# Sums over the target's edges on GpSimd, behind ScalarE copies from PSUM, with one-hots stored in 8 bits

### Which function is being tuned?

```python
logits = jnp.sum(q[dst] * k_j, axis=-1) / np.sqrt(C)
m = jax.ops.segment_max(logits, dst, num_segments=n)
ex = jnp.exp(logits - m[dst])
denom = jax.ops.segment_sum(ex, dst, num_segments=n)
alpha = ex / denom[dst]
agg = jax.ops.segment_sum(alpha[..., None] * v_j, dst, num_segments=n)
```

### What was edited?

`aggregate`: VectorE no longer adds and no longer reads tile numbers. ScalarE copies the 4 results of a step from PSUM to one of two buffers in SBUF (`send`), two steps behind its one-hots, and GpSimd adds them, one instruction for each column, to the same two arrays. TensorE's step k waits for ScalarE's copy of the step that used the same PSUM banks before; VectorE's build of step k+1 waits for TensorE's step k-1. The stored one-hots are 8-bit integers: in the first `scores` ScalarE converts them (`bytes_of`) and SyncE stores them from there, and `aggregate` loads 128 KB of them in a step.

```diff
@@ -148,7 +148,7 @@
         d_msg = nc_dram("tab_msg", [NPAD * TYPES, 2 * D])
         d_spill = nc_dram("spill", [G, P, C, D])
         d_attr = nc_dram("attr", [G, P, C, ED])
-        d_hot = nc_dram("hot", [G, P, C, P], BF16)
+        d_hot = nc_dram("hot", [G, P, C, P], U8)
 
 
         X = sb("x", [P, NT, D])
@@ -191,6 +191,8 @@
                 n *= s
             if dt in (BF16, U16):
                 v = buf[0:parts, at:at + (n + 1) // 2].bitcast(dt)[:, 0:n]
+            elif dt == U8:
+                v = buf[0:parts, at:at + (n + 3) // 4].bitcast(dt)[:, 0:n]
             else:
                 v = buf[0:parts, at:at + n]
                 if dt != F32:
@@ -970,6 +972,7 @@
         IDX = over(XT, T * U * (2 * D + ED), [T, U], U32)
         OH = over(FW, 0, [2, U, P])
         OH16 = over(FW, 0, [2, U, P], BF16)
+        OHB = over(FW, 512, [2, U, P], U8)
         OHT = over(FW, 1024, [2, U, P])
         ATT = over(FW, 2048, [2, U, P], F32, ED)
         SUM = over(FW, 3072, [2, U, D])
@@ -1022,6 +1025,7 @@
             landed = 16 * U
             s_attr = [sem(f"{tag}_attr{k}") for k in range(T)]
             s_hot, s_gate3 = [sem(f"{tag}_hot{b}") for b in range(2)], sem(tag + "_gate3")
+            s_byte = sem(tag + "_byte")
             ops = {"mha": 3, "rules": 6, "gatv2": 4}[kind]
 
             def turned(b):
@@ -1058,7 +1062,7 @@
                             b = k % 2
                             dve.wait_ge(s_ohT.sem, i * T + k + 1)
                             if mha:
-                                dve.wait_ge(s_hot[b].sem, i * (T // 2 * 16) + (k // 2 * 16 + 16))
+                                dve.wait_ge(s_byte.sem, i * T + k + 1)
                             one_hot(dve, OH16[:, b, :, :], dl, i * C + (k + 2) * U).then_inc(s_oh.sem, 1)
                             dve.wait_ge(s_land[k].sem, i * landed + (s_land[k].n + landed))
                             dve.wait_ge(s_q.sem, i * T + k + 1)
@@ -1156,6 +1160,9 @@
                     def copy_one_hots(b):
                         act.activation(OHT[:, b, :, :], turned(b), ACT.Copy).then_inc(s_ohc.sem, 1)
 
+                    def bytes_of(b):
+                        act.activation(OHB[:, b, :, :], OH16[:, b, :, :], ACT.Copy).then_inc(s_byte.sem, 1)
+
                     def load_attrs(i, k):
                         act.dma_start(RING2[:, k, :, :], d_attr[bass.ds(i, 1), :, k * U:(k + 1) * U, :]
                                       .rearrange("g p c d -> (g p) c d")).then_inc(s_attr[k].sem, 16)
@@ -1175,6 +1182,9 @@
                             act.wait_ge(s_ohT.sem, i * T + k + 3)
                             act.wait_ge(s_q.sem, i * T + k + 1)
                             copy_one_hots(b)
+                            if mha and (left > 1 or k < T - 2):
+                                act.wait_ge(s_hot[b].sem, i * (T // 2 * 16) + (k // 2 * 16 + 16))
+                                bytes_of(b)
 
                     if mha:
                         for k in range(T):
@@ -1182,6 +1192,8 @@
                     for b in range(2):
                         act.wait_ge(s_ohT.sem, b + 1)
                         copy_one_hots(b)
+                        if mha:
+                            bytes_of(b)
                     if mha:
                         copy_attrs(0, 1)
                         load_attrs(1, 0)
@@ -1198,10 +1210,10 @@
 
                     def keep_one_hots(i, k):
                         b = k % 2
-                        sp.wait_ge(s_oh.sem, i * T + (k + 1))
+                        sp.wait_ge(s_byte.sem, i * T + (k + 1))
                         sp.sem_inc(s_gate3.sem, 1)
                         sp.dma_start(d_hot[bass.ds(i, 1), :, k * U:(k + 1) * U, :].rearrange("g p c d -> (g p) c d"),
-                                     OH16[:, b, :, :]).then_inc(s_hot[b].sem, 16)
+                                     OHB[:, b, :, :]).then_inc(s_hot[b].sem, 16)
 
                     def turn_of(i, last):
                         for k in range(T):
@@ -1331,7 +1343,7 @@
         VINS = over(XT, 0, [T, U, D]), over(KEPT, 0, [T, U, D])
         MSG = over(XT, 2048, [T, U, D + HD])
         OH4, OH8 = over(FW, 0, [T, U, P]), over(TT, NT * (D + HD), [T, U, P])
-        OHBS = over(TT, NT * (D + HD) + T * U * P, [T, U, P], BF16), over(KEPT, T * U * D, [T, U, P], BF16)
+        OHBS = over(TT, NT * (D + HD) + T * U * P, [T, U, P], U8), over(KEPT, T * U * D, [T, U, P], U8)
 
         SUMS = over(TT, 0, [NT, D + HD]), over(FW, T * U * P, [NT, D + HD])
 
@@ -1343,6 +1355,8 @@
             s_v, s_sum = sem(tag + "_v"), sem(tag + "_sum")
             s_land = [sem(f"{tag}_land{k}") for k in range(T)]
             s_end, s_own = sem(tag + "_end"), sem(tag + "_own")
+            s_zero, s_out, s_add, s_gate2 = sem(tag + "_zero"), sem(tag + "_out"), sem(tag + "_add"), sem(tag + "_gate2")
+            OUT = over(FW, T * U * P + NT * (D + HD), [2, U, D + HD])
             W = D + (HD if heads else 0)
             loops = heads and not add
             landed = 16
@@ -1352,16 +1366,31 @@
             hot = lambda n: OH4[:, n] if n < T else OH8[:, n - T]
             slot = lambda k, e: (2 * k + e) % T
             M = G // 2
-            per = T * (2 + U)
+            per = 2 * T
             sums = lambda k: PS[:, 2 * k:2 * k + 2, :].rearrange("p b (a d) -> p (b a) d", d=256)
-            start = 3 + U
+            start = 2
             head = lambda w: w.rearrange("p g u h -> p (g u) h")
 
             def ready(m, k, e):
 
-                return m * per + (start + (k - 1) * (2 + U) + 1 + e)
-
-            with sem.block() as block:
+                return m * per + (2 * k + 1 + e)
+
+            with sem.block() as block:
+                @block.gpsimd
+                def _(pool):
+                    pool.wait_ge(s_zero.sem, 2)
+                    pool.sem_inc(s_add.sem, 2 * U)
+                    with pool.Fori(0, M) as m:
+                        tiles = tiles_of(pool, ENG.Pool, bt, m * (2 * C))
+                        for k in range(T):
+                            pool.wait_ge(s_out.sem, m * T + (k + 1 + T))
+                            pool.sem_inc(s_gate2.sem, 1)
+                            for j in range(U):
+                                acc = SUMS[j % 2][:, bass.ds(tiles[k * U + j], 1), 0:W]
+                                pool.wait_ge(s_add.sem, m * (T * U) + (k * U + j + 2 * U - 1))
+                                pool.sem_inc(s_gate2.sem, 1)
+                                pool.tensor_tensor(acc, acc, OUT[:, k % 2, j:j + 1, 0:W], ALU.add).then_inc(s_add.sem, 1)
+
                 @block.vector
                 def _(dve):
                     def build(t, m, k):
@@ -1380,32 +1409,24 @@
 
                     def turn_of(m, last):
                         t = Step(s_v, 0 if last else m, per)
-                        tiles = tiles_of(dve, ENG.DVE, bt, m * (2 * C))
                         for k in range(T):
                             if k < T - 1:
+                                dve.wait_ge(s_sum.sem, m * T + (k + T))
                                 build(t, m, k + 1)
                             elif not last:
+                                dve.wait_ge(s_sum.sem, m * T + (k + T))
                                 build(t, m + 1, 0)
-                            dve.wait_ge(s_sum.sem, m * T + (k + 1 + T))
-                            for j in range(U):
-
-                                acc = SUMS[j % 2][:, bass.ds(tiles[k * U + j], 1), 0:W]
-                                t.wait_for(dve, t.k - 1)
-                                t.inc(dve.tensor_tensor(acc, acc, sums(k)[:, j:j + 1, 0:W], ALU.add))
                         return t
 
-                    dve.memset(SUMS[0], 0.0)
-                    s_v.inc(dve.memset(SUMS[1], 0.0))
+                    s_zero.inc(dve.memset(SUMS[0], 0.0))
+                    s_zero.inc(dve.memset(SUMS[1], 0.0))
                     build(s_v, 0, 0)
-                    s_v.wait(dve)
-                    dve.sem_inc(s_v.sem, U)
-                    s_v.n += U
                     assert s_v.n == start
                     with dve.Fori(0, M - 1) as m:
                         t = turn_of(m, False)
                     t.end(M - 1)
                     t = turn_of(M - 1, True)
-                    t.wait(dve)
+                    dve.wait_ge(s_add.sem, M * T * U + 2 * U)
                     total = SUMS[0][:, :, 0:W]
                     s_end.link(dve, dve.tensor_tensor(total, total, SUMS[1][:, :, 0:W], ALU.add))
                     rows = total[:, :, 0:D]
@@ -1435,9 +1456,11 @@
                 @block.tensor
                 def _(pe):
                     pe.sem_inc(s_sum.sem, T)
+                    pe.sem_inc(s_out.sem, T)
                     with pe.Fori(0, M) as m:
                         for k in range(T):
 
+                            pe.wait_ge(s_out.sem, m * T + (k + 1))
                             pe.wait_ge(s_v.sem, ready(m, k, 1))
```

(18 more changed lines are left out.)

### Where does the old version spend its time?

One profiled execution on the slowest core, in us unless ns is written; L12 is line 12 of the kernel. 1 busy time (PEld: TensorE's weight loads), 2 busy tenths in 40 slices (PEclk: granted clock), 3 DMA queues, 4 the chain that ended last, 5 costly groups with the idle time before them and its releaser, 6 DMA issues. The chain is left out here.

```text
span 9843.0 us, 131662 instructions
## 1 busy us (share of the span) xinstructions
PE 5044.3 (51%) x26043; PEld 4146.1 (42%) x26044; DVE 6748.6 (69%) x15119; ACT 2695.7 (27%) x6155; POOL 5024.6 (51%) x5134
## 2 busy tenths in 40 slices
PE   0110145555658888575555555363444465444456
PEld 0110125455535667465224444263444364444445
DVE  9969946666745666775326666777777777777777
ACT  5512225555631222143111111131111142111133
POOL 0037767777766777400017777004777602777710
PEclk9555556666656776688785666695555587555568
DMA  0002222222245676473785555372344374344446
GB/s 13 0 16 50 50 52 51 50 51 50 52 42 171 206 204 204 122 239 97 219 250 154 155 155 156 98 247 70 100 100 100 80 233 135 99 100 101 100 147 208
DMA packets 1095233, 1163.86 MB, mean 118 GB/s; under 512 B 121430, under 2 KB 852351, under 8 KB 1095155
## 3 DMA queue, kind: packets, MB, share of 16 engines
q1 hardware_dynamic: 774467, 670.06, 22.2%
q0 software_dynamic: 187936, 413.32, 18.6%
q10 hardware_dynamic: 132752, 79.71, 2.8%
HBM read 775.30 MB, written 387.30 MB: 118 GB/s over the span
## 5 line engine op out<-in xcount | busy, mean ns | idle before, releaser
L1108 PE MATMUL psum<-sb_qt,sb_fw 128*128 x6688 | 1710.6, 431 | 1798.7 <-DVE sb_xt L994 1777.8
L999 POOL DMA_INDIRECT sb_xt<-scr_tab_xl,sb_xt x1664 | 1674.4, 1006 | 1543.5 <-DVE sb_xt L994 1050.4
L1108 PEld LDWEIGHTS psum<-sb_qt,sb_fw 128*128 128x128 f32 x6688 | 1455.7, 306 | 2032.4 <-issue 2032.3
L1157 ACT ACTIVATE sb_fw<-psum 128x512 f32<-128x512 bf16 x840 | 501.4, 597 | 3764.6 <-PE psum L1102 3759.0
L999 POOL DMA_INDIRECT sb_xt<-scr_tab_dst,sb_xt x880 | 844.4, 960 | 284.6 <-issue 259.9
L999 POOL DMA_INDIRECT sb_xt<-scr_tab_kv,sb_xt x832 | 813.5, 978 | 285.1 <-issue 228.2
L999 POOL DMA_INDIRECT sb_xt<-scr_tab_msg,sb_xt x832 | 800.0, 962 | 299.6 <-issue 226.3
L593 POOL DMA_INDIRECT sb_la<-in_edge_attr,sb_kept x672 | 705.0, 1049 | 285.7 <-issue 219.9
L986 DVE TENSOR_TENSOR sb_fw<-sb_iota,sb_dl 128x512 bf16<-128x512 bf16 x840 | 581.0, 692 | 82.0 <-issue 55.2
L1078 DVE TENSOR_TENSOR sb_fw<-sb_xt,psum 128x512 f32<-128x512 f32 x416 | 285.8, 687 | 466.7 <-DMA sb_xt<-scr_tab_xl,sb_xt 464.7
L485 PE MATMUL psum<-sb_ident,sb_tt 128*128 128x128 f32 x448 | 108.8, 423 | 959.4 <-DVE sb_tt L455 790.0
(11 more groups left out here) (414 smaller groups left out, 11213.3 us busy)
## 6 DMA issues: line engine op xcount, KB each, us to landing
scr_spill<-sb_xt SPq DMA_DIRECT2D x624, 256.0 KB, 2.4
sb_xt<-scr_spill SPq DMA_DIRECT2D x208, 512.0 KB, 4.9
sb_kept<-scr_spill SPq DMA_DIRECT2D x208, 512.0 KB, 5.0
scr_spill<-sb_tt SPq DMA_DIRECT2D x208, 256.0 KB, 2.9
sb_tt<-scr_hot SPq DMA_DIRECT2D x208, 256.0 KB, 5.0
sb_kept<-scr_hot SPq DMA_DIRECT2D x208, 256.0 KB, 5.3
scr_tab_msg<-sb_fw SPq DMA_DIRECT2D x50, 1024.0 KB, 9.2
scr_tab_msg<-sb_fw ACTq DMA_DIRECT2D x25, 2048.0 KB, 14.1
```

The source lines that it names most:

```text
L999: pool.indirect_dma_start(out=ring[:, j, :], out_offset=None, in_=table, in_offset=bass.IndirectOffsetOnAxis(ap=idx[:, j:j + 1], axis=0))\
L1108: m = pe.matmul(qps(b)[:, j, 0:qw], OHT[:, b, j, :], qt[:, bass.ds(tiles[j], 1), :].rearrange("p a q -> p (a q)"), start=True, stop=True)
L1157: act.activation(OHT[:, b, :, :], turned(b), ACT.Copy).then_inc(s_ohc.sem, 1)
```

### What were the times without the change?

| | |
|---|---|
| time, median of 3 runs | 9835.2 us (9834.46 to 9836.83) |
| the profiled execution | 9844.92 us, its span 9843.0 us |
| PE, PEld busy | 51%, 42% |
| DVE busy | 69% |
| ACT busy | 27% |
| POOL busy | 51% |
| mean DMA rate | 118 GB/s over the span |

### What was expected?

VectorE was taken to bound aggregate's steps before, GpSimd to become the question after, with TensorE's 2.12 us a floor. (2.78 - 2.45) x 416 = 137 us off gave 9698 us, range 9600 to 9960.

### What happened to the run time?

The edit hardly moved the run time (-0.31%).

| | before | after |
|---|---|---|
| time, median | 9837.14 us (10 runs, 9834.46 to 9843.85) | 9806.67 us (10 runs, 9801.94 to 9816.16) |
| ratio | 1 | 0.9969, 95% interval 0.9959 to 0.9978 |
| the profiled execution | 9844.92 us, span 9843.0 us | 9806.64 us, span 9804.5 us |

The change takes off about 30 us, 0.3%. That is clear of the noise and under a quarter of the 137 us that were forecast.

A forecast was written before the change was run, and what follows sets the result against it.

The forecast's parts named there:

- The pace before: In aggregate's 416 steps, VectorE sets 2.78 us a step; two builds take 1.29 us, four adds about 1.1.
- The cost of an add on GpSimd: In aggregate, an add of 136 columns costs about 0.41 to 0.48 us, four 1.6 to 1.9 us a step.
- The step without blocking: In aggregate, if GpSimd overlapped VectorE freely, a step would be about 2.35 us, a gain of 180 us.
- Mutual blocking: In aggregate, some blocking between GpSimd's adds and VectorE's products was expected, so a step was taken as 2.45 us.
- The way to the other side: In aggregate, adds and two-input products exclude each other completely: 3.2 us a step, 10010 us; chance about a third.
- The 8-bit one-hots: Conversion in first scores costs nothing, in ScalarE's idle time; aggregate's transfers fall from 768 to 640 KB a step.
- Tile loads: In aggregate, loading tile numbers moves from VectorE to GpSimd and adds 0.4 us a step there.

### Why the prediction missed the size

**The pace before: right in the main.** The forecast said that VectorE set the step of 2.78 us, with its products, its adds and its loads of tile numbers, and that TensorE and the DMA loads had room. Storing the one-hots in 8 bits alone took a sixth of the bytes of a step away and left the time where it was (9835.64 against 9835.01 us), so the loads did not set it. With the sums moved alone the kernel took 9802.1 us, as low as the whole change. The price of 1.1 us for four adds was too high: in the timeline they take 0.93 us from the start of the first to the start of what follows. The rest is time in which VectorE waited for TensorE, 99.3 us over the 416 steps, so that TensorE had less room than the forecast said. These are the groups of VectorE over the whole kernel before, adds and products:

```profile
L1394 DVE TENSOR_TENSOR sb_tt<-sb_tt,psum 128x136 f32 (+1 forms) x832 | 243.7, 293 | 101.1 <-PE psum L1445 99.3 <-DVE sb_xt L1374 0.5 <-DVE sb_fw L1394 0.3
...
L1374 DVE TENSOR_TENSOR sb_xt<-sb_xt,sb_la 128x512 f32<-128x512 f32 x312 | 201.6, 688 | 116.8 <-issue 116.8
```

**The cost of an add on GpSimd: right.** From two copies I took 0.41 to 0.48 us for an add of 136 columns. Undisturbed adds take 0.47 us, and they start 0.42 to 0.44 us apart. With the products out of the way the shortest adds of 128 and 136 columns took 443 and 460 ns, about 2.1 ns a column. The Trainium skill, "GPSIMD Engine Reference", section "Elementwise — side-by-side cycle accounting", gives about 2.6 cycles an element for such an add, which at the 1.2 GHz that the section reckons with is an estimate of 2.2 ns a column; the trace agrees, as far as two sizes so close can tell.

**The step without blocking: priced too high.** I put it at 2.35 us. With the products' second input in PSUM it was 2.13 us. This error of 0.22 us hid part of the next one.

**Mutual blocking: the step that failed.** The forecast said "I expect some mutual blocking with VectorE's products and take 2.45 us". That is 0.10 us a step for blocking. It cost 2.71 - 2.13 = 0.58 us a step, which over 416 steps is 241 us. The step of 2.71 us is thus 0.26 us longer than forecast: 0.48 us too little for blocking, less 0.22 us too much for the rest. The main cause of the small gain is this: an add of GpSimd and a product of VectorE with both inputs in SBUF hold each other up. In the changed kernel an add takes 0.47 us alone and 0.92 us where it starts during a product, 0.67 us in the mean (832 at 659 and 832 at 673 ns), so four add up to 2.66 us in a step of 2.71. The products take 0.92 us in the mean of the last stretch instead of 0.69. When the products' second input was moved to PSUM (the weights left out), with the same count, shape and type, all 1664 adds took 0.44 to 0.49 us, the products 0.685 us, and the kernel took 9574.55 us; with only the change of PSUM banks that this needs it took 9800.8 us. The adds left VectorE's queue and went on waiting for VectorE's products.

The range that was given, 360 us wide, holds the measured time only because it spans both ways of the step; that confirms neither price.

**The way to the other side: its mechanism was there, its size not.** I priced complete exclusion at 1.29 + 1.9 = 3.2 us a step, 10010 us. What happened is that mechanism, instruction by instruction, but two errors lay in the sum. First, 1.9 us adds up whole spans, while adds start 0.42 to 0.44 us apart, so four alone are about 1.7 us. Second, not all of a product's time is lost to the adds: they grow by 4 x (0.666 - 0.473) = 0.77 us a step against 1.29 us of products. Where the two alternate, an add and a product take 0.88 us together (two products in 1.76 us, adds starting at 9602.51, 9603.40 and 9604.28), while alone the adds start 0.43 us apart and the products 0.60 us (1.29 less one duration of 0.69), which adds up to 1.03 us. So the exclusion does not cover whole spans; what part of a span it covers, no run here shows. The Trainium skill, "SBUF — State Buffer", section "Who interferes with whom", says that a VectorE instruction with two SBUF inputs contends with a GpSimd instruction that reads SBUF, and that one with at most one SBUF input, outside the 2-port performance modes, does not. Both halves agree with the trace, 0.92 us for an add in the first case and 0.475 us in the second. It names `tensor_tensor`, which has both inputs in SBUF here. I gave this a chance of about a third as a way to be slower, when the question was not whether but how much.

**The 8-bit one-hots:** I counted their conversion as free, which it is, and the smaller loads as room, which nothing used: with the one-hots back in 16 bits the loads ran at 293 GB/s, and the same steps came out. They may matter at 2.13 us a step, where DMA stood at 0.94 with 8 bits already; that was not tried.

**Tile loads:** I moved them to GpSimd at 0.4 us a step. In the changed kernel part of that time is hidden. The loads stand ahead of the first add of a turn, and GpSimd sits idle there for 0.15 us a step in the mean; the profile puts 26.8 us of this (75 times) down to GpSimd's own add before. With the products out of the way they show as 14.0 us of "issue" in 100 us, 1.3 us once a turn or 0.32 us a step. GpSimd then had room for them.

### What carries over to other kernels?

Before moving elementwise work from VectorE to GpSimd, list what VectorE goes on doing beside it and where each of its operands lies: here two-input products in SBUF took back 241 of the 273 us that the move was worth (1160.5 to 887.6 us in the four stretches), and beside products with one input in PSUM no add was held up. That kernel left the weights out; one that has them in PSUM and gives the right sums was not tried. Look at shortest, median and longest duration of the moved instruction and not at its mean: two clean values, one twice the other, in step with another engine's instructions, are the sign. An engine at 97% busy may be an engine held up.

### What did the runs show of the hardware?

- A GpSimd add of 128x136 f32 in SBUF: 0.47 us alone, 0.92 us when it starts during a VectorE product with two SBUF inputs, up to 1.02 us. The product of 128x512: 0.685 us alone, 0.92 us in the mean beside the adds. With one of the product's inputs in PSUM neither grew.
- The hold-up is counted as busy time on both engines, so a page shows GpSimd at 97% and no wait for VectorE: among the waits of the changed kernel in 9500 to 9700 us none names a product as what an add waited for. The longest are these (engine, what waited, who released it: us in total, times, longest):

```profile
DVE sb_xt L1403 <- PE psum L1468: 69.6, 68, 1.8
ACT sb_fw L1478 <- POOL sb_fw L1392: 59.4, 67, 1.7
PE psum L1468 <- ACT sb_tt L1492: 33.1, 37, 1.5
```

  Together they are the chain that carries GpSimd's pace back: ScalarE's copy waits for the adds, TensorE for the one-hots behind that copy, VectorE for TensorE.
- ScalarE turned 512 columns of 8 bits into f32 in 619 ns, and with the one-hots in 16 bits again the same copy took 619 and 620 ns: the narrower source does not make it shorter.
